# Four unread matmuls behind each pair of turns in a causal attention

### Which function is being tuned?

```python
q = heads(hidden_states @ wq.T + bq)
k = heads(hidden_states @ wk.T + bk)
v = heads(hidden_states @ wv.T + bv)
scores = jnp.einsum('bhqd,bhkd->bhqk', q, k) / np.sqrt(HD)
scores = jnp.where(causal, scores, -jnp.inf)
attn = jax.nn.softmax(scores, axis=-1)
out = jnp.einsum('bhqk,bhkd->bhqd', attn, v)
return out.transpose(0, 2, 1, 3).reshape(B, S, H) @ wo.T + bo
```

### Which lines change?

Behind the turns of a pair, TensorE issues four matmuls of a 128x128 bf16 constant with 256 columns of the same constant. They write the upper half of bank 2 (u 5 to 11) or of bank 6 (u 13 to 15, and u 0 to 3 where a batch came before). Nothing reads what they write: `over_sums` overwrites each half before it is read. There are none at u 4 and 12, and none after the last batch. No wait is added.

```diff
+                def stir(o):
+
+                    for _ in range(4):
+                        nc.tensor.matmul(o[:, S:2 * S], TRB[:, 0, :], TRB[:, :, :].rearrange('p c t -> p (c t)'), start=False, stop=False,
+                                         skip_group_check=True)
+
...
                     for n in (2 * u - LAG, 2 * u - LAG + 1):
                         if (prev or n >= 0) and (new or n < 0):
                             turn(n)
+                    if new and (5 <= u < 12 or u >= 13 or (prev and u < 4)):
+                        stir(bank[2] if 5 <= u < 12 else bank[6])
```

### What does the profiler show before the change?

How to read it: one execution, slowest core, us unless ns; L and a number is a source line. 1 busy time by engine, 2 the same in 40 slices (tenths; PEclk the granted TensorE clock), 3 DMA queues, 4 the chain that set the end, 5 groups by cost and what they waited for, 6 DMA issues and landing times.

```text
span 3848.9 us, 56721 instructions
## 1 busy us (share of the span) xinstructions
PE 3107.1 (81%) x19164; PEld 2627.6 (68%) x19164; DVE 2188.6 (57%) x5486; ACT 1487.6 (39%) x3661; POOL 1114.8 (29%) x1085
## 2 busy tenths in 40 slices
PE   4588999999999649794797967378888675986698
PEld 2476888888888538694586857356666574875596
DVE  3654555555555464565635656556667656645664
ACT  2124444344444302333523433255566343424342
POOL 2002222222232300434504345401011455431533
PEclk8798999999999769897799978667777896997899
DMA  2002111111111110232002334400000263311232
GB/s 74 1 14 75 65 44 69 61 46 64 42 64 68 31 26 1 71 107 71 25 8 71 101 98 114 109 4 1 1 1 1 72 156 104 104 48 48 82 108 66
DMA packets 115095, 222.71 MB, mean 58 GB/s; under 512 B 17313, under 2 KB 66945, under 8 KB 110273
## 3 DMA queue, kind: packets, MB, share of 16 engines
q1 hardware_dynamic: 80754, 149.30, 12.2%
q0 software_dynamic: 21472, 58.36, 6.0%
q10 hardware_dynamic: 12672, 12.58, 0.9%
HBM read 172.74 MB, written 47.85 MB: 57 GB/s over the span
## 4 chain that ended last, share of the span: by engine, by line
PE 37%; issue 29%; DVE 16%; POOL 8%; ACT 5%; DMA 3%; another core or an unknown queue 1%; SPq 0%; DVEq 0%; ACTq 0%; POOLq 0%
PE bank L502 9%; PE bank L504 8%; PE bank L503 8%; POOL HWL L1737 3%; PE bank L1997 2%; POOL KL L1753 2%; POOL YG L1498 2%; PE bank L1081 1%; DVE ST L528 1%; ACT XN L552 1%; PE bank L1103 1%; PE bank L2013 1%; DMA MXG<-dxn,IDX 1%; DVE SG L749 1%
## 5 line engine op out<-in xcount | busy, mean ns | idle before, releaser
L1488 POOL DMA_INDIRECT MXG<-dxn,IDX x250 | 238.4, 954 | 336.5 <-PE bank L1081 168.0
L1753 POOL TENSOR_TENSOR QL<-QG,QH 128x512 fp32r<-128x512 f32 x64 | 83.1, 1298 | 729.5 <-ACT QH L1645 729.5
L1498 POOL DMA_INDIRECT YG<-dyo,POSI x192 | 188.4, 981 | 258.3 <-DMA dyo<-YS 110.3
L1683 DVE TENSOR_TENSOR X<-bank,X 128x512 f32<-128x512 f32 x128 | 82.5, 687 | 226.9 <-PE bank L504 226.9
L2174 DVE COPY PT<-bank 128x384 f32<-128x384 f32 x256 | 134.0, 551 | 136.3 <-PE bank L1997 132.6
L622 PE MATMUL bank<-TAB,XN 128*128 128x128 f32 x320 | 72.8, 384 | 166.1 <-ACT XN L552 127.7
L1480 POOL TENSOR_TENSOR MWL<-RAW,MWH 128x608 fp32r<-128x608 f32 (+2 forms) x118 | 181.5, 1548 | 84.8 <-ACT MWH L1184 78.4
L1478 POOL CAST MWH<-RAW 128x608 fp32r<-128x608 f32 (+2 forms) x78 | 55.0, 706 | 467.2 <-DVE X L884 367.0
L502 PE MATMUL bank<-MWH,SHH 128*128 128x256 f32 x352 | 112.6, 320 | 89.6 <-DVE SHL L1357 60.1
L502 PE MATMUL bank<-MWH,GH 128*128 x500 | 174.3, 349 | 2.8 <-issue 1.1
L622 PEld LDWEIGHTS bank<-TAB,XN 128*128 128x128 f32 x320 | 52.2, 196 | 179.3 <-ACT XN L552 114.0
(11 more groups left out here) (439 smaller groups left out, 11349.7 us busy)
## 6 DMA issues: line engine op xcount, KB each, us to landing
dyo<-YS SPq DMA_DIRECT2D x250, 128.0 KB
RAW<-in_wheads SPq DMA_DIRECT2D x68, 320.0 KB
RAW<-in_eL SPq DMA_DIRECT2D x64, 304.0 KB
BB<-dgates SPq DMA_DIRECT2D x17, 1024.0 KB, 4.6
GB<-dgates SPq DMA_DIRECT2D x17, 1024.0 KB, 6.7
dxn<-XN ACTq DMA_DIRECT2D x16, 512.0 KB
RAW<-in_eL SPq DMA_DIRECT2D x32, 256.0 KB
RAW<-in_sL SPq DMA_DIRECT2D x18, 384.0 KB
```

What stands on the lines that cost most here:

```text
L1488: nc.gpsimd.indirect_dma_start(MXG[:, n % XGS, :], None, dxn, bass.IndirectOffsetOnAxis(ap=IDX[:, b:b + 1], axis=0)).then_inc(x_in[n % XGS ...
L1498: nc.gpsimd.indirect_dma_start(YG[:, i % YGS, :], None, dyo[0:m.blocks * P, :], bass.IndirectOffsetOnAxis(ap=POSI[:, c * NT + t:c * NT + t ...
L1753: nc.gpsimd.tensor_tensor(lo[:, :], src[:, :], f32(hi[:, :]), ALU.subtract).then_inc(qk_ready, 1)
```

### How fast was the old version?

| | us |
|---|---|
| median of 3 runs | 3843.06 |
| lowest and highest | 3838.31, 3849.7 |
| the profiled execution | 3850.75 (span 3848.9) |
| TensorE busy over the span | 3107.1 (81%) |
| VectorE busy | 2188.6 (57%) |
| ScalarE busy | 1487.6 (39%) |

### What was expected?

TensorE was taken to bound the third attention's loop at the low clock level, with VectorE close behind at the high one. Savings of 49 us less costs of 15 and 20 were given as a 15 to 20 us gain: 3822 us, range 3768 to 3878.

### Did it help?

New time over old: 1.003, so close to no change.

The changed kernel takes 3857.41 us, the median of 39 runs (3845.21 to 3871.94), beside 3844.78 us for the kernel before in 39 runs (3832.34 to 3860.41). The ratio is 1.003 with an interval of 1.0021 to 1.004: it is slower by 8 to 15 us. The forecast was 3822 us and a gain.

A forecast was written before the change was run, and what follows sets the result against it.

The forecast's parts named there:

- the number of pairs at the low level: Third attention: some 59 pairs run at the low level, all but 20 reach the high one; 39 save about 1.25 us each.
- the sum: Third attention: 49 us saved, less 15 us for 17 groups and 20 us for 91; stated gain near 15 to 20 us.
- the chance of a high level everywhere: Third attention: if the clock is at the high level everywhere, the gain is near 50 us or more.
- The price of a group: On TensorE behind a pair's turns: 0.43 us at the high level, half of it absorbed by waits; 0.85 at the low.
- The other side: Spread-row waits stay empty, clock falls after them, some 50 groups at 0.85 us: about 3885 us; chance of slower 0.32.

### Why was the prediction wrong?

A batch is one sequence; its 16 pairs of heads are u 0 to 15, and the stage is the third attention with its eight batches.

- **Main cause.** TensorE's granted clock falls in the middle of nearly every batch, at u 5, in or just behind a wait of about 2 us for rows that ScalarE copies to SBUF, and the four added matmuls stand behind the turns, outside these waits. They raise the stage's clock only from 0.76 to 0.83 and are paid for in order. With 360 matmuls of the same form put at the waits for these rows (23 of the 30 places have a wait of 1.4 to 2.2 us) and none behind the turns, the clock was 0.91, the stage fell from 465 to 438 us and the kernel to 0.9917 (0.9893 to 0.9941) of the time before. The waits with nothing in them keep the clock down; how many matmuls are added doesn't decide it, since 432 in the other place made the kernel slower, 1.003 (1.0021 to 1.004).
- **The step that failed** was the number of pairs at the low level. The forecast took 59 before and 20 after, so that 39 pairs would be won. By the records of the clock it was 50 before and 30 to 32 after, so about 20 were won, half of what the sum needed. Of those left, 11 to 12 lie at u 5 and 6 at the unfilled waits, in each of the three profiles, and about as many around the end of a batch (u 15 to 1). Since fewer pairs were won than forecast, more groups fell at the low level: 27, where the forecast had 17.
- **The sum, done again.** As written it gives 49 less 15 less 20, or 14 us, and not 15 to 20; the 3822 us are 21 below the 3843 us that stood before and lean on the chance of a high level everywhere. (The stage was 17% idle, not 16; that moves nothing.) With the measured counts the same prices give 25 us saved (20 pairs), 23 us for 27 groups at the low level and 17 for half the length of the other 81: a loss of an estimated 15 us. The kernel lost 12.6, but the stage, which the sum is about, only 4. So the count explains the sign, and the agreement in size is in part luck.
- **The price of a group was right where it can be read.** At the low level the pair u 6 went from 5.65 to 6.50 us, the whole 0.85 us of the group. At the high level, in a batch that ran wholly at it, 14 groups of 0.43 us cost 2.9 of 6.0 us, the half that was forecast. What the groups absorbed was the wait for VectorE's masks (25.0 and 22.3 us before, 14.6 to 15.6 after); of the wait for the copied rows they absorbed nearly nothing (46.4 and 45.2 us before, 44.9 to 46.8 after).
- **How it adds up in the stage.** Mean of two profiles before and three after: u 0 to 4 won 13 us (126.2 to 113.1), u 5 and 6 lost 11 (99.5 to 110.9), u 7 to 12 stayed (130.9 and 130.3), u 13 to 15 lost 7 (108.4 to 115.0). The stage went from 464.9 to 469.3 us, 4 us longer. With the seven groups of u 5 to 11 alone the kernel took 1.0031 (1.0012 to 1.0051) of the time before; with those of u 13 to 15 and 0 to 3 alone 1.000 (0.9979 to 1.0021).
- **The other side was named, and priced too high.** The forecast said that the waits for the copied rows might stay, empty, and that the clock would fall after them as before, at about 3885 us. They did stay. The time was 3857 because 20 pairs were still won and because some 27 of the groups fell at the low level (a quarter of their matmuls start 0.21 us apart, the others 0.11), not 50.
- **What stays open.** The stage accounts for 4 of the 12.6 us. The rest of the span varied from 3379 to 3395 us over the three profiles of the changed kernel (mean 3388) and was 3384 and 3385 us in the two of before, so the other 8 us can't be placed with these profiles: the stage may be longer in the mean of many runs, or a later stage may be. That the added instructions cost something outside the stage is neither shown nor excluded. Beside another set of runs the same kernel came out at 1.0019 (0.9997 to 1.0041). Nor is the wait the only thing that brings the clock down at u 5: in four of the sixteen batches profiled of the kernel before, and in two of eight with the waits filled, it fell just ahead of the wait, and no run shows why.

The Trainium skill, "TensorE: Matmul & The Clock Gate", section "HAM oscillation — how this bites in real kernels", tells of a loop in which a wait in every iteration brings the clock down again each time. In this the trace agrees: u 5 and 6 ran at 0.62 with the 2.04 us wait empty and at 1.00 with it filled. The waits of that loop are longer, about 3 to 5 us; here the waits at the fall are of 1.8 and 2.04 us.

### What carries over to other kernels?

When the clock falls in a loop, find the wait that lies at its fall, and issue the idle work directly ahead of that wait in program order, sized to be shorter than it at the high level (1.3 us of matmuls in 2.0 us here). Matmuls elsewhere were paid for in full where TensorE was the bound and by half where it nearly kept pace with another engine; count how many pairs of the loop change their level before taking a mean clock as the gain. A higher mean clock is no saving by itself: here it went from 0.76 to 0.83 with a longer stage, and from 0.91 to 0.96 with 7 us more.

### What did the runs show of the hardware?

- **Narrow matmuls run beside each other.** Matmuls of 32 rows by 256 columns started 0.01 us from the score matmuls, also of 32 rows (2692.11 and 2692.12 us), while after four full ones the scores started 0.99 us behind the first of them (2715.19 and 2716.18 us, at the low level). The Trainium skill, "TensorEngine Tiling (Array Packing)", section "The Solution", says that the array can work as independent smaller tiles, and these starts agree. The pair u 6 then cost 6.01 us at the low level in place of 6.50 with full matmuls and 5.65 with none; the clock of the stage was 0.78 in place of 0.82 to 0.83.
- **The falls of the clock can repeat with the loop, and differ from run to run.** In the first profile of before, four batches on end took 61.4 us with the clock falling at the same pairs; in the second profile of the same kernel the six batches of the loop took 59.2 to 61.4 us, with falls at other places. That loop and clock hold each other in step is a guess that no run tests. The Trainium skill, "TensorE: Matmul & The Clock Gate", section "Part 1: The HAM clock gate", says that the monitor runs freely and doesn't start with the kernel, so that the same kernel differs from run to run; the two profiles agree with that. A single profile is a poor measure of some tenths of a per cent here: the changed kernel's first one had a stage of 466.7 us, the next two 471.9 and 469.4.
